# Two transformer layers on one core: a new order of all steps, with small work moved from VectorE to ScalarE and GpSimd

### What is the reference?

```python
x = x + L0_xattn(_layernorm(x), ctx, ctx)            # softmax(q k' / sqrt(8)) v, then @ Wo + bo
x = x + L0_ffn(_layernorm(x))                        # 8 experts of 128 -> 256 -> 128, square(relu(h)), the best 2 of 8 weighted
x = x + L1_xattn(ctx, _layernorm(x))                 # attention to the context, residual and layernorm inside
x = x + L1_ffn(_layernorm(x))                        # self-attention over 512 tokens with rotated q and k,
                                                     # rmsnorm, shared swiglu, 8 routed experts (best 2), rmsnorm
```

### What was edited?

All steps get a new order, and new sets name the steps that run elsewhere. In before's kernel all 16 squares of the first expert block run on ScalarE; now 9 do and 7 run on VectorE. Nine of twelve copies of transposed maxima go from VectorE to ScalarE (`ACT_MAX_ROWS`). Five of twelve splits of maxima go to GpSimd, in five operations in place of four (`MAXIMA_ON_POOL`). For four splits of queries or keys the middle part is cast on ScalarE and the low part subtracted on GpSimd (`LOW_ON_POOL`). Three norms and one addition go to GpSimd (`NORM_ON_POOL`, `ADDED_ON_POOL`), and batch 1's product with gamma and its sum (`FIN1 1`), which were on GpSimd, go to VectorE. For four expert sums VectorE multiplies the whole PSUM tile by the weights once (`weigh`) and GpSimd adds (`POOL_SUMS`). For two of the query stacks ScalarE starts the transfers of the high part. The products of zeros have new places and counts, 146 in place of 194. Two waits on VectorE (`bn_stats` to `bn_aggr`, and between the passes of a sum) are per tile instead of for the last instruction. The values lie 16 elements apart in place of 32. The loads of the last weights (`LOAD f1`) stand later in the order.

```diff
+VALUE_PITCH = 16
...
-    XT n2 1, QS 1 1, SMAX 2 0 1 0, SMAX 2 0 1 1, SMAX 2 0 1 2, VP 0, SMAX 2 0 1 3, SMAX 1 1 0 0, SMAX 1 1 1 0,
-    SMAX 1 1 2 0, SMAX 1 1 3 0, SMAX 1 1 4 0, SMAX 1 1 5 0, SMAX 1 1 6 0, SMAX 1 1 7 0, MCH 1 1 0, SMAX 2 0 2 0,
-    MTR 1 1 0, SMAX 2 0 2 1, SMAX 2 0 2 2, SMAX 2 0 2 3, SMAX 2 0 3 0, ST 1 1 0 0, LOAD f1 0, SMAX 2 0 3 1,
-    SMAX 2 0 3 2, SMAX 2 0 3 3, ST 1 1 1 0, SMAX 2 0 4 0, SMAX 2 0 4 1, SMAX 2 0 4 2, MCH 2 0 0, PV 1 1 0 0,
...
-    ST 2 1 6 2, GT 0, ST 2 1 7 2, GTE 0, PV 2 1 3 0, PV 2 1 3 1, ST 2 1 6 3, ST 2 1 7 3, GH 0 1, PV 2 1 3 2,
-    PV 2 1 3 3, OTR 2 1 1, OTR 2 1 2, OC 2 1 3, OTR 2 1 3, RO 0 0 0, XT z2 1, OP 2 1, STAT r1 1, NORM r1 1, RO 0 0 1,
-    RO 0 1 0, XT fl 1, RO 0 1 1, STAT r2 0, GH 1 0, NORM r2 0, GH 1 1, SO 1, GT 1, GTE 1, RO 1 0 0, RO 1 0 1,
-    RO 1 1 0, RO 1 1 1, STAT r2 1, OUT 0, NORM r2 1, OUT 1
-"""
...
-ACT_SQUARES = {("FH", b, e) for b in range(B) for e in range(E)}
-ACT_MAX_ROWS = set()
-SUM_ON_POOL = ()
-KEYS_BY_ACT = False
-DVE_GUARDS = {("ST", 1, b, p, 0) for b in range(B) for p in range(1, HP, 2)}
...
-MISC_PLACES = """
-    PV 1 0 0 0 3, PV 1 0 1 0 2, SMAX 2 0 0 3 3, SMAX 2 0 1 3 1, SMAX 1 1 0 0 3, SMAX 1 1 2 0 2, MTR 1 1 0 1,
-    SMAX 2 0 2 2 2, SMAX 2 0 3 0 3, ST 1 1 0 0 3, SMAX 2 0 3 1 1, SMAX 2 0 3 2 3, ST 1 1 1 0 2, SMAX 2 0 4 0 3,
-    SMAX 2 0 4 1 3, ST 1 1 3 0 3, ST 1 1 4 0 3, SMAX 2 0 5 0 1, ST 1 1 6 0 2, SMAX 2 0 5 1 3, PV 1 1 1 0 2,
-    PV 1 1 2 0 4, PV 1 1 3 0 2, ST 2 0 1 1 2, SMAX 2 0 6 0 2, ST 2 0 2 1 1, ST 2 0 2 2 1, ST 2 0 4 0 1, ST 2 0 5 3 1,
-    SMAX 2 1 1 0 2, SMAX 2 1 1 1 1, SMAX 2 1 1 3 1, SMAX 2 1 2 0 3, SMAX 2 1 3 2 1, ST 2 0 7 3 3, ST 2 1 1 0 2,
-    SMAX 2 1 4 1 1, SMAX 2 1 4 2 1, SMAX 2 1 5 0 1, SMAX 2 1 5 2 1, ST 2 1 3 3 1
-"""
-OWN_PLACES = """
-    CKV 0 10, XT n0 1 3, QS 0 1 3, SMAX 0 0 0 0 10, MTR 0 0 0 6, ST 0 0 0 0 4, XT z0 0 3, ST 0 1 4 0 4, XT n1 0 1,
-    OTR 0 1 2 2, OTR 0 1 3 3, XT n2 0 3, QS 1 0 1, SMAX 1 0 0 0 16, MTR 1 0 0 2, ST 1 0 0 0 4, QS 2 0 3, FY 1 3 2,
-    SMAX 2 0 0 0 16, XT n2 1 2, SMAX 1 1 0 0 2, MTR 1 1 0 5, ST 1 1 0 0 1, MTR 2 0 0 1, ST 2 1 2 0 1, OP 2 1 3
-"""
-FIRST_PRODUCTS = 2
...
+    STAT n2 1, NORM n2 1, SMAX 2 0 0 0, XT n2 1, SMAX 2 0 0 1, SMAX 2 0 0 2, QS 1 1, SMAX 2 0 0 3, LOWQ 1 1,
+    SMAX 2 0 1 0, SMAX 2 0 1 1, SMAX 2 0 1 2, VP 0, SMAX 2 0 1 3, SMAX 1 1 0 0, SMAX 1 1 1 0, SMAX 1 1 2 0,
+    SMAX 1 1 3 0, SMAX 1 1 4 0, SMAX 1 1 5 0, MCH 2 0 0, SMAX 1 1 6 0, MTR 2 0 0, SMAX 1 1 7 0, MCH 1 1 0,
+    SMAX 2 0 2 0, MTR 1 1 0, SMAX 2 0 2 1, SMAX 2 0 2 2, SMAX 2 0 2 3, ST 1 1 0 0, SMAX 2 0 3 0, SMAX 2 0 3 1,
+    ST 1 1 1 0, SMAX 2 0 3 2, ST 1 1 2 0, SMAX 2 0 3 3, ST 1 1 3 0, SMAX 2 0 4 0, ST 1 1 4 0, SMAX 2 0 4 1,
...
+    PV 2 1 3 1, ST 2 1 6 3, ST 2 1 7 3, GT 0, GTE 0, GH 0 0, PV 2 1 3 2, PV 2 1 3 3, OC 2 1 3, GH 0 1, OTR 2 1 3,
+    SO 0, XT z2 1, RO 0 0 0, OP 2 1, STAT r1 1, NORM r1 1, RO 0 0 1, RO 0 1 0, XT fl 1, RO 0 1 1, GT 1, STAT r2 0,
+    GH 1 0, GH 1 1, NORM r2 0, SO 1, GTE 1, RO 1 0 0, RO 1 0 1, RO 1 1 0, RO 1 1 1, STAT r2 1, OUT 0, NORM r2 1,
+    OUT 1
+"""
...
+ACT_SQUARES = steps_of_set("""
+    FH 0 1, FH 0 2, FH 1 0, FH 1 2, FH 1 3, FH 1 4, FH 1 5, FH 1 6, FH 1 7
+""")
+ACT_MAX_ROWS = steps_of_set("""
+    MTR 0 0 0, MTR 0 1 1, MTR 1 0 0, MTR 2 0 0, MTR 1 1 0, MTR 2 0 1, MTR 2 0 2, MTR 2 1 0, MTR 2 1 1
+""")
+SUM_ON_POOL = steps_of_set("")
+LOW_ON_POOL = steps_of_set("""
+    QS 0 1, QS 1 0, KP 0, QS 1 1
+""")
+MAXIMA_ON_POOL = steps_of_set("""
+    MCH 2 0 0, MCH 2 0 1, MCH 2 0 2, MCH 2 1 0, MCH 2 1 2
+""")
+NORM_ON_POOL = steps_of_set("""
+    NORM n0 1, NORM n2 0, NORM n4 1
+""")
+HIGH_BY_ACT = steps_of_set("""
+    QS 1 1, QS 2 1
+""")
+ADDED_ON_POOL = steps_of_set("""
+    Z1 1
+""")
+POOL_SUMS = steps_of_set("""
+    FY 1 0, FY 1 1, FY 1 2, RO 0 0 0
+""")
+DVE_GUARDS = steps_of_set("""
+    ST 1 0 1 0, ST 1 0 2 0, ST 1 0 3 0, ST 1 0 4 0, ST 1 0 5 0, ST 1 0 6 0, ST 1 1 5 0, ST 1 1 6 0, ST 1 1 7 0
+""")
+MISC_PLACES = """
+    XT n0 1 5, SMAX 0 0 0 0 2, SMAX 0 0 5 0 6, SMAX 0 1 0 0 1, SMAX 0 1 1 0 6, PV 0 1 3 0 1, SMAX 1 0 0 0 16,
+    SMAX 2 0 1 2 2, SMAX 2 0 1 3 3, SMAX 1 1 3 0 4, SMAX 2 0 2 0 7, SMAX 2 0 2 3 6, ST 1 1 2 0 4, ST 1 1 3 0 2,
+    SMAX 2 0 5 0 4, ST 2 0 0 3 4, MTR 2 0 1 3
+"""
+OWN_PLACES = """
+    CKV 0 5, XT n0 0 5, SMAX 0 0 0 0 13, ST 0 1 3 0 1, XT n1 0 12, SMAX 2 0 0 0 27, SMAX 2 0 0 3 1, SMAX 2 0 1 0 3,
+    ST 2 0 1 1 1
+"""
+FIRST_PRODUCTS = 2
...
-        V = pair("V", [P, T, H, VW])
-        Vc = [pair(f"Vc{l}", [P, H, VW]) for l in range(2)]
+        V = pair("V", [P, T, H, VALUE_PITCH])
+        Vc = [pair(f"Vc{l}", [P, H, VALUE_PITCH]) for l in range(2)]
+        weighed = [sb(f"weighed{i}", [P, 2, N]) for i in range(2)]
...
+                if step in NORM_ON_POOL:
+                    src, dst = NORMS[kind]
+                    pool.wait_ge(*after("RSTD", kind, b))
+                    for t in range(T):
+                        last = pool.tensor_scalar(dst[b][:, t, :], src[b][:, t, :], mv[b][:, t, 0:1], rstd[b][:, t:t + 1],
+                                                  ALU.subtract, ALU.mult)
+                    last.then_inc(normed[step], 1)
...
+            def MCH(step, layer, b, c):
+                if step not in MAXIMA_ON_POOL:
+                    return
+                m = turn_of_chunk[layer, b, c]
+                if m < 2:
+                    pool.wait_ge(blanked, 1)
+                else:
+                    pool.wait_ge(*misc.full(chunks_[m - 2]))
+                    if chunk_before(layer, b, c, 2) not in MAXIMA_ON_POOL:
+                        pool.wait_ge(*after(*chunk_before(layer, b, c, 2)))
+                pool.wait_ge(*pairs.read(score_units(layer, b, c)[-1]))
+                m_, r, c_ = max_operands(layer, b, c)
+                link(pool.tensor_scalar(r, m_, -1.0, None, ALU.mult))
+                link(pool.tensor_copy(c_[:, :, 0, :], r))
+                link(tt(r, r, c_[:, :, 0, :], ALU.subtract))
+                link(pool.tensor_copy(c_[:, :, 1, :], r))
+                tt(c_[:, :, 2, :], r, c_[:, :, 1, :], ALU.subtract).then_inc(max_parts[step], 1)
...
+            def take_low(step, *args):
+                whole = (of_low[step[0]],) + args
+                if whole in SUM_ON_POOL:
+                    rotation(whole)
+                if whole in LOW_ON_POOL:
+                    low, left, mid = split_of(whole)
+                    pool.wait_ge(*part(1, *whole))
+                    tt(low, left, mid, ALU.subtract).then_inc(part_sems[whole][2], 1)
...
+            def FY(step, b, k):
+                if step not in POOL_SUMS:
+                    return
+                pool.wait_ge(*pairs.read(step))
+                for s in last_pool_sum(step):
+                    pool.wait_ge(*pool_sum(s))
+                n = summed.index(step)
+                link(tt(X[b][:, :, :], X[b][:, :, :], weighed[n % 2][:, 0, :].rearrange("p (t d) -> p t d", t=T), ALU.add))
+                tt(X[b][:, :, :], X[b][:, :, :], weighed[n % 2][:, 1, :].rearrange("p (t d) -> p t d", t=T),
+                   ALU.add).then_inc(done["SUMP"], 1)
...
+            def cast_mid(step, *args):
+                whole = (of_low[step[0]],) + args
+                if whole in SUM_ON_POOL:
+                    cast_parts(whole)
+                if whole in HIGH_BY_ACT and (whole[0] == "KP" or whole[:2] == ("QS", 2)):
+                    stack(nc.scalar, whole, (0,))
+                if whole in LOW_ON_POOL:
+                    _, left, mid = split_of(whole)
+                    act.wait_ge(*rest_of(whole))
+                    nc.scalar.copy(mid, left).then_inc(part_sems[whole][1], 1)
...
-                        ins = V_.bn_stats(bn[b][:, t, :], src[b][:, t, :])
-                    link(ins)
+                    marks = [mark(V_.bn_stats(bn[b][:, t, :], src[b][:, t, :])) for t in range(T)]
+                else:
+                    marks = tile_stats[b]
                 for t in range(T):
+                    dve.wait_ge(dve_chain, marks[t])
                     ins = V_.bn_aggr(mv[b][:, t, :], bn[b][:, t, :])
...
+                if step in POOL_SUMS:
+                    weigh(step, gw[b][:, :, 2 * k:2 * k + 2].rearrange("p t u -> p u t"))
+                    return
...
+            def weigh(step, weights):
+                n = summed.index(step)
+                if n >= 2:
+                    dve.wait_ge(*pool_sum(summed[n - 2]))
+                dve.wait_ge(*pairs.full(step))
+                view = "p u (k d) -> p u k d"
+                tt(weighed[n % 2][:, :, :].rearrange(view, d=P), pair_ps(step)[:, :, :].rearrange(view, d=P),
+                   weights.unsqueeze(3).broadcast_to([P, 2, T, P]), ALU.mult).then_inc(pairs.read_sem(step), 1)
...
+                if step in POOL_SUMS:
+                    weigh(step, gw[b][:, 2 * pr:2 * pr + 2, E // 2 * half:E // 2 * (half + 1)])
```

(224 more changed lines are left out.)

193 lines of the change are left out of this document (97 added, 96 removed).

### Where does the old version spend its time?

The page is one execution under the profiler, slowest core; times in us unless marked ns, Lnnn a source line. Parts: engine busy times, 40 slices in busy tenths (PEclk is TensorE's granted clock), DMA queues, the critical chain, the costliest instruction groups (busy, mean ns, idle before and its releaser), DMA issues.

```text
span 348.5 us, 5160 instructions
## 1 busy us (share of the span) xinstructions
PE 308.9 (89%) x1888; PEld 137.5 (39%) x1888; DVE 266.9 (77%) x710; ACT 161.8 (46%) x182; POOL 47.6 (14%) x38
## 2 busy tenths in 40 slices
PE   6769999999789999966799898898999989999980
PEld 2333446685346266622322122232233333544630
DVE  5887652439856788999999999989999515588895
ACT  5308678543126773201027584756659898103000
POOL 3400010002103911020038141000001000011001
PEclk9989999999969999999899999999999999999996
DMA  6444640000400000323023100510000000000001
GB/s 178 116 128 134 204 138 2 1 2 15 106 0 17 0 0 3 107 74 92 7 59 102 50 9 0 159 30 4 2 8 3 0 6 0 0 2 1 0 0 60
DMA packets 13656, 15.83 MB, mean 45 GB/s; under 512 B 3648, under 2 KB 11584, under 8 KB 13632
## 3 DMA queue, kind: packets, MB, share of 16 engines
q1 hardware_dynamic: 12048, 10.12, 10.7%
q10 hardware_dynamic: 1584, 5.38, 4.9%
HBM read 6.46 MB, written 0.52 MB: 20 GB/s over the span
## 4 chain that ended last, share of the span: by engine, by line
PE 39%; DVE 30%; issue 12%; POOL 5%; ACT 5%; SPq 4%; DMA 3%; POOLq 0%; DVEq 0%; ACTq 0%
PE pairs_ps L564 27%; DVE mx L1061 14%; PE out_ps L564 5%; DVE mx L1065 4%; SPq L433 4%; ACT pT L861 3%; POOL pT L528 3%; PE misc_ps L564 3%; DMA qT<-qpl 1%; PE pairs_ps L733 1%; PE misc_ps L733 1%; DMA qT<-mpl 1%; POOL rstd L500 1%; DVE XN L976 1%; DVE turned L948 1%
## 5 line engine op out<-in xcount | busy, mean ns | idle before, releaser
L861 ACT ACTIVATE pT<-pairs_ps 128x1024 f32<-128x1024 f32 (+1 forms) x96 | 93.7, 1025 | 62.4 <-PE pairs_ps L564 61.9
L1061 DVE TENSOR_REDUCE mx<-pairs_ps 128x2 f32<-128x1024 f32 x64 | 74.3, 1212 | 1.7 <-PE pairs_ps L564 1.6
L564 PE MATMUL pairs_ps<-experts,hid 128*128 128x128 f32 (+1 forms) x352 | 62.0, 333 | 0.2 <-ACT pT L861 0.2
L564 PEld LDWEIGHTS pairs_ps<-experts,hid 128*128 128x128 f32 x352 | 45.3, 192 | 17.3 <-issue 16.7
L500 POOL TENSOR_TENSOR rstd<-var,consts 128x4 f32<-128x4 f32 x14 | 14.6, 1042 | 244.1 <-DVE var L968 128.9
L564 PE MATMUL pairs_ps<-XT,experts 128*128 128x512 f32 x96 | 46.1, 622 | 0.4 <-DVE mx L1065 0.4
L564 PE MATMUL misc_ps<-ones,zeros 128*128 128x512 bf16 x100 | 31.8, 405 | 3.3 <-POOL ones L552 2.5
L564 PE MATMUL out_ps<-pT,V 128*9 128x512 f32 x256 | 32.3, 594 | 0.3 <-issue 0.3
L528 POOL TENSOR_SCALAR pT<-pT 77x1024 f32<-77x1024 f32 x8 | 23.3, 2930 | 43.0 <-ACT pT L861 43.0
L1231 DVE SCALAR_TENSOR_TENSOR X<-pairs_ps,gw,X 128x128 f32<-128x128 f32 x64 | 18.1, 344 | 12.4 <-PE pairs_ps L564 12.1
L564 PE MATMUL pairs_ps<-ones,zeros 128*128 128x512 bf16 x94 | 26.7, 418 | 0.8 <-DVE identb L1297 0.5
(11 more groups left out here) (169 smaller groups left out, 315.1 us busy)
## 6 DMA issues: line engine op xcount, KB each, us to landing
qT<-qpl SPq DMA_DIRECT2D x36, 128.0 KB, 2.4
kT<-kpl SPq DMA_DIRECT2D x12, 128.0 KB, 2.5
experts<-in_f ACTq DMA_DIRECT2D x3, 417.0 KB, 3.2
experts<-in_f ACTq DMA_DIRECT2D x2, 514.0 KB, 4.3
experts<-in_f0y ACTq DMA_DIRECT2D x2, 512.0 KB, 5.5
wb<-in_wb ACTq DMA_DIRECT2D x1, 640.0 KB, 3.7
X<-in_x SPq DMA_DIRECT2D x2, 256.0 KB, 4.4
trig<-in_trig ACTq DMA_DIRECT2D x1, 512.0 KB, 3.7
```

The source lines that it names most:

```text
L564: return nc.tensor.matmul(out, lhsT, rhs, start=start, stop=stop)
L861: nc.scalar.activation(pT[n % PT_BUFS][0:rows_, 2 * (p % 2):2 * (p % 2) + 2, :], pair_ps(step)[0:rows_, :, :], ACT.Exp, scale=SCALE[layer] ...
L1061: V_.tensor_reduce(mx[k][:, t, :, i], ps[:, :, :], AX.X, ALU.max).then_inc(pairs.read_sem(step), 1)
```

### How fast was the old version?

| | before |
|---|---|
| time, median of 3 runs | 349.52 us (349.42 to 350.56) |
| the profiled execution's own time | 350.33 us |
| its span in the profile | 348.5 us |
| TensorE busy | 308.9 us (89%), 1888 matmuls |
| VectorE busy | 266.9 us (77%), 710 instructions |
| ScalarE busy | 161.8 us (46%), 182 instructions |
| GpSimd busy | 47.6 us (14%), 38 instructions |
| products of zeros | 194, 58.1 us of TensorE's busy time |

### What was predicted before the run?

VectorE was taken to set the pace in the second layer's score stage, TensorE later. Gains of 7 us there, perhaps 1 from expert sums and 1 from products of zeros made 9 us less: 340.5, predicted 341 us, range 333 to 351.

### Faster or slower?

Run time went up by 4.1%.

| | before | after |
|---|---|---|
| time, median | 349.88 us (349.42 to 350.56, 4 runs) | 364.43 us (362.35 to 366.10, 4 runs) |
| profiled execution, its span | 350.33 us, 348.5 us | 365.48 us, 363.4 us |
| mean granted clock of TensorE | 0.972 | 0.922 |
| TensorE busy, products of zeros in it | 308.9 us, 58.1 us | 308.0 us, 34.9 us |
| VectorE busy | 266.9 us | 260.5 us |

The ratio of the times is 1.0411 (95% interval 1.0346 to 1.0476): the change makes the kernel 4.1% slower, 14.6 us.

A forecast was written before the change was run, and what follows sets the result against it.

The forecast's parts named there:

- Products of zeros fall from 194 to 146: Whole kernel: fewer products of zeros, about 0.31 us each, mostly in TensorE's slack, counted as 1 us gained.
- The slower case named: GpSimd's longer operations delay maxima transposes and norms, TensorE's clock falls for longer stretches: 355 us; chance of slower 0.20.
- 5 us of slow matmuls: Part of the slower case: TensorE's granted clock at its lower level for longer stretches, with fewer products, costs 5 us.
- 10 us of lost VectorE pace: Part of the slower case: GpSimd's longer operations delay the transposes of maxima and the norms, costing 10 us.
- VectorE loses 9.9 us of work in the score stage, of which 7 us count: Second layer's score stage, about 140 to 260 us: 9.9 us less VectorE work, 7 us counted because new chains are longer.
- the order taken as neutral: The forecast's sum has no term for the new order of steps; it says TensorE-bound stages keep their matmuls.
- 9.9 and 6 less, 8.6 more for the squares: VectorE work: score stage 9.9 us less, four expert sums 6 us less (perhaps 1 in time), seven squares 8.6 us more.
- Six squares more on VectorE in the first expert stage count nothing: Six of seven squares moved to VectorE, about 1.22 us each, cost no time since TensorE was full there.

### Why was the prediction wrong?

The main cause: the new tables of products of zeros leave TensorE's waits empty for 0.8 to 2.95 us at about ten places, the granted clock falls to 1.2 GHz at most of them, and it is there for 51.2 us in place of 13.7. With 77 more products in those gaps and nothing else changed, the kernel took 350.9 us in place of 364.4 at a clock of 0.984: 13.5 of the 14.6 us lost.

- *"Products of zeros fall from 194 to 146; ... they cost about 0.31 us each, mostly in TensorE's slack: 1 us"* gained. This is the step that failed, by its sign: in place of 1 us gained, 13.5 us were lost. The products were priced by what they take and not by what they hold up. The new tables put 27 products before the first scores of attention 2, and none before the matmul at 32.93 us, where TensorE waited 2.74 us and then ran 13.7 us at half its clock. The count says little: what matters is which waits are filled, and that no product stands before a step that could run. The kernel before with the new tables alone took 370.4 us, 20 us more than with its own; at most 15 us of that are the clock (an estimate, half of the 30.7 us that it was longer at the lower level), and products in the way show in its trace, three groups of 2.2 to 2.8 us before the first expert block.
- *The slower case named: longer operations on GpSimd delay transposes and norms, and with fewer products the clock falls, 355 us.* Half of this is what came. The clock fell, and cost 13.5 us where the prediction put "5 us of slow matmuls"; the "10 us of lost VectorE pace" did not come, for with the gaps filled the kernel is as fast as before. That 355 us lies nearer to the measured 364.4 us than the forecast of 341 us is partly luck. The clock cost more because the first falls meet stretches in which TensorE is the limit. There a fall costs up to half its length: at 33.8 to 47.5 us TensorE was busy for all of 13.7 us at 0.50, and the mark behind it came 5.1 us later than with the gap filled. The Trainium skill, page "TensorE: Matmul & The Clock Gate", section "HAM oscillation — how this bites in real kernels", counts half of all slow time as the penalty. By that rule the 44.4 us between 51.2 and 6.8 us (the changed kernel with the gaps filled) would cost 22 us, an estimate; the measured 13.5 us is less. Some of the slow time fell where VectorE or a transfer was the limit, as in 204.5 to 218.2 us, where TensorE was busy 11.07 of 13.7 us.
- *VectorE loses 9.9 us of work in the score stage, of which 7 us count.* In its own stage about this much came: with the gaps filled, from the input of attention 2 to the last exponential the kernel takes 149.2 us against 156.2 before, 7.0 us less. The step that failed here is to count this as time of the whole kernel, with the order taken as neutral. The stages ahead of it take 4.2 us more (141.3 against 137.1), the end behind it 3.2 us more, and the sum is 350.9 us against 350.3 of the kernel before measured beside it, which is no difference (ratio 0.9997 to 1.0061). What makes the 4.2 us stays open.
- *The order taken as neutral.* It is not. At the same clock of 0.922 the new order with all moved work put back took 373.0 us, 8.6 us more than with it. Before's order with the work moved took 369.4 us, 19 us more than without it, of which the clock can make about 8. Neither half was a gain by itself as it was built; what each would cost with products fitted to it is not known.
- *Where the gain of the score stage went.* With the gaps filled the last exponential comes at 290.5 us, 2.8 us earlier than before's 293.3, but the end takes 58.4 us in place of 55.2. Before, gated products, gates and the shared sum of batch 0 (`GH 0 0`, `SO 0`, `GT 0`) stood ahead of the last exponentials; the new order puts them behind, where TensorE is the limit (20.00 of 20 us in 300 to 320). So part of the 7.0 us may be work moved behind the mark: the two stretches together are 3.8 us shorter. This is read from the two orders and the marks; it was not tried by itself.
- *The sizes of the moved pieces.* Over the whole kernel the forecast's terms make 7.3 us less of VectorE's work (9.9 and 6 less, 8.6 more for the squares). Measured with the gaps filled it is 259.6 us against 266.9, 7.3 us less. This agrees partly by luck: single pieces had the forecast sizes, but operations that stayed on VectorE grew beside GpSimd's, a term that the forecast did not have (last section).
- *Six squares more on VectorE in the first expert stage count nothing.* Right within that stage: from the first to the eighth hidden unit of batch 0 it is 19.6 us before and 20.1 after.

### What carries over to other kernels?

Products that only keep TensorE busy belong to the order they were fitted to. After any reordering look through the timeline for TensorE's idle stretches ahead of each fall of the granted clock and fill those, and take out products that stand before a step that could run; a count or a total of busy time shows neither. A forecast for moved work has to follow the chain that now waits for the slower engine, and not only the engine that is relieved. When order, placement and fillers change together, try them apart, and fit the fillers anew each time: here the new fillers alone cost 20 us, the moved work in the old order 19 us, the new order without the moved work 18 us, and the whole with its gaps filled cost nothing. The first three ran with fillers made for another kernel, so they are no prices of the parts.
